# Attention and expert layer on one core: softmax probabilities turned on VectorE and through DRAM, with a new step order

**Trace summary.** How to read it: one execution, slowest core, us unless ns; L and a number is a source line. 1 busy time by engine, 2 the same in 40 slices (tenths; PEclk the granted TensorE clock), 3 DMA queues, 4 the chain that set the end, 5 groups by cost and what they waited for, 6 DMA issues and landing times.

```text
span 1570.7 us, 32266 instructions
## 1 busy us (share of the span) xinstructions
PE 1520.1 (97%) x9138; PEld 1327.7 (85%) x9139; DVE 954.0 (61%) x2563; ACT 761.1 (48%) x1690; POOL 777.3 (49%) x701
## 2 busy tenths in 40 slices
PE   7799999999999999999999999988899999999997
PEld 6698898889888888888988898887788888888886
DVE  5556655666566556665665566658555555555476
ACT  4444444444444444444444444446555555555454
POOL 3344445454444544544545445443455555555376
PEclk9899999999999999999999999999999999999999
DMA  8533333333333332333233323368788888988995
GB/s 284 163 100 111 119 115 94 107 111 119 97 97 117 114 107 87 124 116 107 87 114 114 119 87 111 116 210 221 132 216 229 220 217 221 226 219 212 282 365 194
DMA packets 147043, 243.41 MB, mean 155 GB/s; under 512 B 16863, under 2 KB 66527, under 8 KB 146417
## 3 DMA queue, kind: packets, MB, share of 16 engines
q1 hardware_dynamic: 125440, 201.89, 39.2%
q0 software_dynamic: 20064, 40.86, 14.0%
q10 hardware_dynamic: 1488, 0.04, 0.1%
HBM read 161.59 MB, written 90.58 MB: 161 GB/s over the span
## 4 chain that ended last, share of the span: by engine, by line
PE 52%; issue 20%; POOL 11%; ACT 6%; DMA 5%; DVE 3%; SPq 1%; ACTq 0%; POOLq 0%; DVEq 0%
PE bank L1308 17%; PE bank L1231 15%; PE bank L1372 7%; PE bank L1259 7%; POOL kTl L790 3%; POOL pp L781 3%; ACT qkT L987 3%; POOL rnorm L775 3%; ACT kTh L993 2%; PE bank L1207 2%; PE bank L1359 2%; DVE qkn L1551 1%; DMA w_raw<-in_w2T 1%; PE bank L1242 1%; DMA passing<-in_wqkvT 1%
## 5 line engine op out<-in xcount | busy, mean ns | idle before, releaser
L1308 PE MATMUL bank<-wh,xh 128*128 128x512 f32 (+2 forms) x896 | 339.5, 379 | 10.3 <-DVE qkn L1551 5.9
L1308 PE MATMUL bank<-wl,xh 128*128 128x512 f32 (+2 forms) x896 | 327.9, 366 | 0.0
L1308 PE MATMUL bank<-wh,xl 128*128 128x512 f32 (+2 forms) x896 | 327.0, 365 | 0.0
L775 POOL TENSOR_TENSOR rnorm<-ssmax,nhalf 128x4 f32<-128x4 f32 x128 | 131.8, 1030 | 392.9 <-DVE ssmax L1543 387.6
L1308 PEld LDWEIGHTS bank<-wh,xh 128*128 128x128 f32 x896 | 170.2, 190 | 52.9 <-DVE qkn L1551 27.4
L999 ACT ACTIVATE pp<-pp,neg_mx 128x256 f32<-128x256 f32 x256 | 127.2, 499 | 171.2 <-DVE neg_mx L1583 171.2
L1308 PEld LDWEIGHTS bank<-wh,xl 128*128 128x128 f32 x896 | 169.9, 190 | 28.7
L1308 PEld LDWEIGHTS bank<-wl,xh 128*128 128x128 f32 x896 | 170.3, 190 | 21.2
L1014 ACT ACTIVATE oh<-bank 128x512 fp32r<-128x512 f32 x64 | 38.2, 597 | 248.3 <-PE bank L1372 248.3
L1551 DVE TENSOR_TENSOR qkn<-bank,rnorm 128x512 f32<-128x512 f32 x128 | 88.3, 690 | 103.6 <-POOL rnorm L775 103.6
L1395 PE MATMUL bank<-woh,oh 128*128 128x256 f32 (+1 forms) x512 | 146.5, 286 | 1.8 <-DVE xr L1616 1.8
(11 more groups left out here) (225 smaller groups left out, 3822.0 us busy)
## 6 DMA issues: line engine op xcount, KB each, us to landing
w_raw<-in_w2T SPq DMA_DIRECT2D x71, 512.0 KB
qk_d<-tq SPq DMA_DIRECT2D x64, 512.0 KB, 2.6
qkT<-qk_d SPq DMA_DIRECT2D x256, 128.0 KB, 2.9
eo_d<-zero_d SPq DMA_DIRECT2D x36, 256.0 KB
xt<-in_xT SPq DMA_DIRECT2D x33, 256.0 KB, 3.2
xr<-in_x SPq DMA_DIRECT2D x32, 256.0 KB, 2.6
x_d<-xr SPq DMA_DIRECT2D x32, 256.0 KB, 2.1
eo_d<-xr SPq DMA_DIRECT2D x32, 256.0 KB, 2.3
```

Source lines behind the costliest of these rows:

```text
L775: pool.tensor_tensor(rnorm[:, :], ssmax[:, :], nhalf[:, :], ALU.pow).then_inc(rn_s, 1)
L1308: mm = pe.matmul(b[:, 0:n], a[:, par, c, :], wt[:, c, cols], start=(c == 0 and k == 0), stop=(c == DC - 1 and k == 2))
```

**Old kernel.**

| what | value |
|---|---|
| time, median of 3 runs (range) | 1571.25 us (1570.24 to 1571.5) |
| profiled execution, its own time | 1572.43 us |
| its span on the core | 1570.7 us |
| busy over the span: PE, DVE, ACT, POOL | 97%, 61%, 48%, 49% |
| 200 to 900 us: busy PE, DVE, ACT, POOL | 693.68, 432.55, 312.26, 337.94 us of 700 |
| 200 to 900 us: DMA share, rate | 0.34, 108 GB/s |
| 200 to 900 us: transposes of L1359 | 352, which is 22 steps of 16 |
| 1060 to 1100 us (end of the attention): busy PE | 34.99 of 40 us |
| exponentials, L999 ACT | 499 ns each, four to a group of heads |
| granted TensorE clock, mean | 0.99 |

**Reference program.**

```python
q, k, v = split(x @ Wq.T, x @ Wkv.T)                 # 8 heads of 128
q, k = l2norm(q) * q_scale, l2norm(k) * k_scale
# a block of 128 rows looks at its own keys and at those of the block before
sim = where(mask, einsum('bhnid,bhnjd->bhnij', q * 8, kw), min)
o = einsum('bhnij,bhnjd->bhnid', softmax(sim), vw) * sigmoid(x @ Wg.T + bg)
x = layernorm(x + o @ Wo.T)
# 8 experts, the best two of each row, and one shared expert
y = sum over the two experts of weight * (silu(x @ w1.T) * (x @ w3.T)) @ w2.T
z = (silu(x @ ws1.T) * (x @ ws3.T)) @ ws2.T
out = layernorm(x + y + z)
```

**Change tried.** Both groups' probabilities go the way of q and k: `turn_p` moves to VectorE, which transposes into `tq`; SyncE writes `tq` to a new DRAM tensor `p_d` and reads it back into `pT`. `tq`, used twice a step before, is now used four times. `turn_p` on TensorE, and ScalarE's copies, go. The out-projection, but for the last block's, goes into the two banks `psT`, its two halves apart in the step. All engines get a new order within a step. The program's stretch after the last step is reordered too, and a subtraction there is shared by GpSimd and VectorE.

```diff
 # SyncE
+            def write_p(u, g, first):
+                if not first:
+                    sp.wait_ge(p_in, 64 * (2 * u + g - 1))
+                    settled(sp)
+                write_blocks(turned_before(u + 1, 2 * g), p_d[g])
+            def read_p(u, g, first):
+                sp.wait_ge(tq_out, 16 * turned_before(u + 1, 2 * g) + 16)
...
+                    sp.wait_ge(pv_s, 2 * u + g)
+                settled(sp)
+                read_blocks(pT[:, :, :, :].rearrange("p a j c -> p a (j c)"), p_d[g], p_in)
 # SyncE, step
+                if attn_on:
+                    write_p(s - 1, 0, u_first)
+                    read_p(s - 1, 0, u_first)
+                turn_heads(s, 0, first)
+                if attn_on:
+                    write_p(s - 1, 1, u_first)
+                    read_p(s - 1, 1, u_first)
+                turn_heads(s, 1, first)
+                if out_on:
+                    store_rows(s - 2, par)
 # TensorE
             def values(u, g, first):
-                pe.wait_ge(ptev, 4 * u + 2 * g + 2)
+                pe.wait_ge(p_in, 64 * (2 * u + g + 1))
...
-                                       pT[:, hh, k * P:(k + 1) * P], start=(k == 0), stop=(k == 1))
+                                       pT[:, :, 2 * hh + k, :], start=(k == 0), stop=(k == 1))
 # TensorE, step (old order: q0, out-projection, scores 0, k0, scores 1, q1, k1,
 # turn_p 0, v0, values 0, turn_p 1, v1, v2, values 1)
+                    scores(u, 0, False)
+                    project(s, "q0", par, False)
+                project(s, "k0", par, False)
+                scores(u, 1, u_first)
+                if out_on:
+                    project_out(w, w_first, group=counted, halves=(0,))
+                project(s, "q1", par, False)
+                project(s, "k1", par, False)
+                values(u, 0, u_first)
+                if out_on:
+                    project_out(w, w_first, halves=(1,))
...
+                project(s, "v0", par, False)
+                project(s, "v1", par, False)
+                project(s, "v2", par, False)
+                values(u, 1, u_first)
 # VectorE
+            def turn_blocks(n, src):
+                if not (isinstance(n, int) and n == 0):
+                    dve.wait_ge(tq_out, 16 * n)
+                    settled(dve)
+                dve.transpose(tq[:, :, :, :].rearrange("p b n c -> p n b c"), src).then_inc(tq_s, 1)
+            def turn_p(u, g):
+                dve.wait_ge(pn_s, 2 * u + g + 1)
+                settled(dve)
+                turn_blocks(turned_before(u + 1, 2 * g),
+                            pp[:, g * HPG:(g + 1) * HPG, :].rearrange("p h (k b c) -> p (h k) b c", b=B, c=R))
 # VectorE, step
+                mask_max(u, 0, 1 - par, u_first)
+                gate_scale(u, 0, u_first)
                 sums(s, 0)
+                turn_p(u, 0)
                 scale(s, 0, attn_on)
+                sums(s, 1)
+                mask_max(u, 1, 1 - par, u_first)
+                scale(s, 1, attn_on)
+                turn_heads(s, 0)
...
+                gate_scale(u, 1, u_first)
                 sums(s, 2)
+                turn_p(u, 1)
                 scale(s, 2, attn_on)
...
                 sums(s, 3)
                 scale(s, 3, attn_on)
+                turn_heads(s, 1)
+                heads_low(s, 0, False)
```

More of the change, by code:

```diff
@@ L386, in routed, with turned_before @@
             return 2 + RS * g + k
+        def turned_before(s, k):
+            if isinstance(s, int) and s in (0, NT):
+                return max(0, 4 * s - 2) + k // 2
+            return 4 * s - 2 + k
         def settled(eng):
@@ L523, in store_rows, with write_blocks, read_blocks @@
                 sp.dma_start(eo_d[bass.ds(w * P + T, P), :], zero_d).then_inc(zero_out, 16)
+            def write_blocks(n, dst):
+                sp.wait_ge(tq_s, n + 1)
+                settled(sp)
+                sp.dma_start(dst, tq[:, :, :, :].rearrange("p b j c -> p b (j c)")).then_inc(tq_out, 16)
+            def read_blocks(dst, src, signal):
+                for b in range(B):
+                    sp.dma_start(dst[b * R:(b + 1) * R, :, :], src[:, b, :].rearrange("(a r) n -> r a n", a=B))\
+                      .then_inc(signal, 16)
             def turn_heads(s, g, first):
-                sp.wait_ge(tq_s, 2 * s + g + 1)
-                settled(sp)
+                n = turned_before(s, 2 * g + 1)
                 if not first:
                     sp.wait_ge(qk_in[g], 64 * s)
-                settled(sp)
-                sp.dma_start(qk_d[g], tq[:, :, :, :].rearrange("p b j c -> p b (j c)")).then_inc(tq_out, 16)
-                sp.wait_ge(tq_out, 32 * s + 16 * g + 16)
+                    settled(sp)
+                write_blocks(n, qk_d[g])
+                sp.wait_ge(tq_out, 16 * n + 16)
                 settled(sp)
@@ L541, in turn_heads, with load_rows @@
                 settled(sp)
-                for b in range(B):
-                    sp.dma_start(qkT[b * R:(b + 1) * R, 1 - g, :, :, :, :].rearrange("p a j h c -> p a (j h c)"),
-                                 qk_d[g, :, b, :].rearrange("(a r) n -> r a n", a=B)).then_inc(qk_in[g], 16)
+                read_blocks(qkT[:, 1 - g, :, :, :, :].rearrange("p a j h c -> p a (j h c)"), qk_d[g], qk_in[g])
+            def write_p(u, g, first):
+                if not first:
+                    sp.wait_ge(p_in, 64 * (2 * u + g - 1))
+                    settled(sp)
+                write_blocks(turned_before(u + 1, 2 * g), p_d[g])
+            def read_p(u, g, first):
+                sp.wait_ge(tq_out, 16 * turned_before(u + 1, 2 * g) + 16)
+                settled(sp)
+                if first and g == 0:
+                    sp.wait_ge(wog_s, 2)
+                else:
+                    sp.wait_ge(pv_s, 2 * u + g)
+                settled(sp)
+                read_blocks(pT[:, :, :, :].rearrange("p a j c -> p a (j c)"), p_d[g], p_in)
+            def load_rows(t, tpar, middle):
+                if middle or t >= 2:
+                    sp.wait_ge(x2_out[tpar], 32 * (t // 2) if isinstance(t, int) else 16 * (t - tpar))
+                    settled(sp)
+                sp.dma_start(xr[:, tpar, 0:D], x[bass.ds(t * P, P), :]).then_inc(xr_in[tpar], 16)
             def step(s, j, middle=False, group=None):
@@ L548, in step @@
                 proj_on, attn_on, out_on = stages(s, middle)
+                first = not middle and s == 0
+                u_first = not middle and s == 1
                 if middle or s + 1 < NT:
@@ L562, in step @@
                         sp.dma_start(eo_d[2 * T + k * P:2 * T + (k + 1) * P, :], zero_d).then_inc(zero_out, 16)
[L563 to L570, removed]
+                if attn_on:
+                    load_rows(s - 1, 1 - par, middle)
+                if first:
                     sp.wait_ge(w_lo, 6)
@@ L575, in step @@
                           .then_inc(wo_in[n], 16)
-                if not middle and s == 1:
+                if u_first:
                     sp.wait_ge(kv_clear, 2)
                     sp.dma_start(zero_d.rearrange("p (h d) -> p h d", d=P), kTh[:, 1, 0:HPG, :].bitcast(F32)).then_inc(zero_in, 16)
-                if proj_on:
-                    for g in range(2):
-                        turn_heads(s, g, first=(not middle and s == 0))
+                if attn_on:
+                    write_p(s - 1, 0, u_first)
+                    read_p(s - 1, 0, u_first)
+                turn_heads(s, 0, first)
+                if attn_on:
+                    write_p(s - 1, 1, u_first)
[3 more added lines that the diff above has]
+                    store_rows(s - 2, par)
             in_steps(sp, step)
-            sp.wait_ge(proj, 7 * NT)
+            u = NT - 1
+            load_rows(u, 1, True)
+            sp.wait_ge(proj, 7 * u + 7)
+            sp.dma_start(sh_raw, w13T[E, :, :].rearrange("(c p) n -> p c n", p=P)).then_inc(sh_in, 16)
             sp.wait_ge(x_lo, NT + 1)
-            sp.wait_ge(ss_s, 4 * NT)
             for q in range(2):
                 load(q, q)
-            sp.dma_start(sh_raw[:, :, :], w13T[E, :, :].rearrange("(c p) n -> p c n", p=P)).then_inc(sh_in, 16)
+            sp.wait_ge(ss_s, 4 * NT)
             load(2, 2)
+            write_p(u, 0, False)
+            read_p(u, 0, False)
+            load(3, 3)
             weights(0)
             sp.wait_ge(sim_s, 4 * NT)
-            load(3, 3)
             sp.dma_start(sh2_raw[:, :, :], w2T[E, :, :].rearrange("(c p) n -> p c n", p=P)).then_inc(sh2_in, 16)
-            store_rows(NT - 2, 0)
-            weights(1)
-            weights(2)
+            write_p(u, 1, False)
+            store_rows(u - 1, 0)
+            sp.wait_ge(sh_lo, 2)
+            for e in (1, 2):
+                weights(e)
+            read_p(u, 1, False)
             weights(3)
@@ L1001, in exps @@
                 ins.then_inc(exp_s, 1)
[L1003 to L1008, removed]
             def o_high(u, g, first):
@@ L1044, in step @@
```

(133 more changed lines are left out.)

124 lines of the change are left out of this document (39 added, 85 removed).

**Estimate beforehand.** The prediction took TensorE to bound the kernel: 1571 us, less 61 us of TensorE work removed, plus 4 us for small stalls and the last step, gave about 1514 us, 8 times in 10 between 1500 and 1540.

**After the run.** The kernel now needs 10.2% more time.

| what | before | after |
|---|---|---|
| time, median | 1571.38 us (1570.24 to 1571.59) | 1731.29 us (1730.89 to 1735.7) |
| ratio after to before, 95% interval | | 1.1023 (1.1006 to 1.1041) |
| busy over the span: PE, DVE, ACT, POOL | 97%, 61%, 48%, 49% | 87%, 63%, 41%, 44% |
| 200 to 1000 us: steps, by the turns of q and k on VectorE, two a step | 50 turns, 25 steps | 44 turns, 22 steps |
| one step | 31.8 us | 36.4 us |

A forecast was written before the change was run, and what follows sets the result against it.

The forecast's parts named there:

- TensorE bounds before, and loses 1.9 us of work a step: TensorE, busy 693.68 of 700 us, loses two batches of probability turns: about 1.9 us a step, 61 us over 32 steps.
- VectorE's added work is no limit as a sum: Two added VectorE turns a step, 1245 ns each, raise its busy time from about 19.7 to 22 of 30 us.
- The path from the first scores to the first values product: Within a step: masking/exponentials 4.5, normalising 1.9, turn 1.25, bounce 5.5, hand-overs 0.5 us; TensorE has 15.6 us of work meanwhile.
- Small stalls: Across the whole kernel, small stalls were to give back 2 us in all of the predicted gain.
- The last step, with less to hide its bounce behind: In the last step, the DRAM bounce has less work to hide behind, giving back about 2 us more.
- The strongest way to the other side: Bounce slowed by doubled DMA traffic, or VectorE held by shared buffer: TensorE waits 2.5 us a step, 1590 us; slower: 0.09.

**Why the prediction was wrong.**

The forecast was 1514 us, faster by 4%; the kernel took 1731 us, slower by 10%. The main cause is a ring through each step: four bounces through DRAM, one behind the other through one queue and the DMA engines, about 5.8 us each, and then the next softmax, held in the engines' new order behind the landing of the last one. Both parts were cut singly and together; the kernels without the probabilities' bounce leave the blocks of 32x32 where they lie and serve to measure only:

| | four bounces | probabilities' bounce left out |
|---|---|---|
| new order as it came | 1731 us | 1605 us |
| second heads taken in within the next step, ahead of its exponentials | 1633 us | 1541 us |

The kernel before took 1567 to 1571 us beside these runs. The bounce is worth 126 us in the order as it came and 93 us in that of the second row, the hold 98 us and 65 us; together 190 us. Each is worth less when the other is gone, and cutting one alone does not make the change a gain.

Point by point:

- **TensorE bounds before, and loses 1.9 us of work a step: right.** With the ring cut on both sides TensorE's busy time is 783.29 us over 26.5 steps, 29.6 us a step, against 693.68 over 22, 31.5 us, before: 2.0 us less, at a granted clock of 1.00 in both. The kernel gained 29 us rather than 61: its 30 steps from the first block's values product to that of the last block but one took 30.1 us each in place of 31.7, 48 us in all, and the start and the last block gave 4 and 14 us back.
- **VectorE's added work is no limit as a sum: right.** It was busy 636 of 800 us in the kernel that took 1541 us.
- **The path from the first scores to the first values product takes 13.7 us of 15.6, with 2 us to spare: this is the step that failed.** In three steps of the trace, from 594 to 691 us, that path takes 21 to 24 us. It was laid out as if it stood alone. It added a write of 2.6 us and a read of 2.9 us, and left out that SyncE issues the four reads for 1.74 us, that a write beside reads takes 3.4 us, and, what weighs most, when the path starts. In the step from 632 us the mask begins over 5 us after the scores are done, since VectorE and ScalarE stand behind the heads of the step before. The prediction priced one bounce and its latency; the kernel has four in series, 26 us from the first write to the last landing, and 11 us from there to the next first write; in the next step it is 24 and 12 us, where four scatters of the routing on GpSimd stand in the way. Either pair adds up to more than the 31.8 us that a step took before.
- **Small stalls may return 2 us in all: wrong by the size of the case.** The step grew by 4.55 us where it was to shrink by 1.9, with 5.2 us of TensorE's waits in it.
- **The last step, with less to hide its bounce behind, returns 2 us more: far too small.** The last block took 24 us more than before. TensorE stood 11.18 us in one wait for the second half of its probabilities, whose write and reads landed after 8.96 and 9.12 us while the weights of the experts were loaded. With the probabilities' bounce left out, and the second heads taken in within the next step, the last block still took 14 us more, so part of it belongs to its new order.
- **The strongest way to the other side, 2.5 us of wait a step by DMA traffic or by the shared buffer, 1590 us: half of it was there, too small.** The buffer is not it: with one of their own for the probabilities the kernel took 1722 us. That the sequencer's issue counts shows with one DMA in place of four for each read: 1671 us. The traffic plays its part inside a link: with that and a buffer of their own for the probabilities, the writes that run beside a read landed after 4.8 to 5.1 us instead of 3.4 to 3.6, and the kernel took 1704 us.

One loss came on top, as a consequence. Behind some of its waits TensorE ran slowly for a while, as its timeline of after shows:

```profile
609.88 0.63 PE L1334 MATMUL bank<-wh,xh 128*128 128x512 f32 x1 [2.27 <-DVE qkn L1565]
610.31 0.63 PE L1334 MATMUL bank<-wl,xh 128*128 128x512 f32 x1
...
613.87 0.40 PE L1334 MATMUL bank<-wl,xh 128*128 128x512 f32 x1
614.10 0.39 PE L1334 MATMUL bank<-wh,xl 128*128 128x512 f32 x1
```

After 2.27 us of idling, products of 512 columns start 0.43 us apart for 3.4 us, against 0.23 us later: the lower of the two clock levels, 1.2 GHz, and then 2.4. The granted clock is 0.54 from 609.8 to 613.3 us and 1.00 from 613.6 to 616.8 us. From 200 to 1000 us it is 0.97 where it was 1.00. This hides TensorE's gain in the busy times: 685.91 us over 22 steps are 31.2 us a step. What was not taken apart is how the 65 to 98 us of the hold divide between ScalarE, VectorE and GpSimd.

**What to carry to other kernels.**

A latency that fits behind other work is only hidden if nothing in program order behind it is needed sooner: lay out the whole ring, from one step's write to the next step's same write, and not one path through one step. Work moved from the bounding engine to a chain of transfers must be counted in series wherever one queue waits for each landing before it goes on, in landing plus issue. And when a step is set by a ring, look for the engine that stands behind a late landing with work that was ready: moving that wait into the next step was worth 65 to 98 us here. "DMA: Bandwidth & Descriptors" of the Trainium skill says in "Rules for kernel authors" to issue a DMA early and to wait for its semaphore late, and these runs agree. Last, price a transfer by what else the DMA engines carry at that time: from its write to its last landing one bounce took 7.9 us in a step (from 627.27 us) and 19.6 us in the last block (from 1192.16 us), beside the loading of weights.

**What the runs showed of the hardware.**

- Four reads issued from one sequencer took 1.74 us of issue, on the path; with one in their place the kernel took 60 us less. "DMA: Bandwidth & Descriptors" of the Trainium skill, "Issuing engines are not separate DMA queues", calls the time that it takes to initiate a DMA usually small beside the DMA itself. For one of these reads the trace agrees, some 0.43 us beside a landing of 2.9 us; four in a row made 1.74 us of each bounce.
- A small VectorE operation can take seven times as long beside GpSimd. In the changed kernel `ssmax`, 128x4, took 0.17 us at 646.94 and 1.26 us at 642.89, while GpSimd normalised `pp` from 642.24 to 644.14 us, and ended with it; its mean rose from 239 to 586 ns. "SBUF — State Buffer" of the Trainium skill, "SBUF: two separate sides", describes a port pair that GpSimd and some kinds of VectorE operations lock against each other, for a whole instruction, and the trace agrees with that. In the step shown it cost little, as VectorE then waited for that normalising anyway.
- VectorE turned 128x1024 in place in 1.25 us, as long as from one tile into another.
- A write of 512 KB landed after 2.6 us in the kernel before, and in the changed kernel's last block, with the DMA engines nearly full of weights, after 8.96 us.
